# All routing steps to the slots ahead of block 0's recurrence on VectorE, with the orders of TensorE and ScalarE around them

**Trace summary.** One profiled execution on the slowest core, in us unless ns is written; L12 is line 12 of the kernel. 1 busy time (PEld: TensorE's weight loads), 2 busy tenths in 40 slices (PEclk: granted clock), 3 DMA queues, 4 the chain that ended last, 5 costly groups with the idle time before them and its releaser, 6 DMA issues.

```text
span 396.4 us, 7598 instructions
## 1 busy us (share of the span) xinstructions
PE 347.9 (88%) x2246; PEld 316.1 (80%) x2247; DVE 248.5 (63%) x596; ACT 225.6 (57%) x487; POOL 187.1 (47%) x184
## 2 busy tenths in 40 slices
PE   2895759999899998299999999999999998997792
PEld 2784548878788886299999999999999987877682
DVE  5958789696978969045545545555555459587323
ACT  2899363757668594055555555555555465784540
POOL 6000007787887878224444444444444459213331
PEclk9878797999999999589999999999999999999978
DMA  8999500114131331302212221222222029955938
GB/s 229 302 241 213 99 0 16 48 42 120 47 113 42 82 104 47 74 22 68 69 54 66 68 64 56 67 67 55 65 67 67 34 36 156 115 79 83 173 46 154
DMA packets 53780, 35.16 MB, mean 89 GB/s; under 512 B 5600, under 2 KB 51472, under 8 KB 53760
## 3 DMA queue, kind: packets, MB, share of 16 engines
q1 hardware_dynamic: 36480, 19.44, 21.0%
q0 software_dynamic: 16464, 14.95, 18.6%
q10 hardware_dynamic: 816, 0.52, 0.4%
HBM read 19.16 MB, written 15.74 MB: 88 GB/s over the span
## 4 chain that ended last, share of the span: by engine, by line
PE 49%; POOL 20%; DVE 11%; ACT 9%; issue 7%; DMA 2%; ACTq 0%; DVEq 0%; SPq 0%
POOL slots L472 20%; PE pair L795 12%; PE pair L778 6%; PE pair L786 6%; PE pair L780 6%; PE pair L779 6%; PE turned L760 2%; PE bytok L639 2%; PE bytok L677 2%; DVE state L1192 2%; ACT xn L874 2%; DMA rec_room<-in_L_attn_w_a_dram 1%; PE pair L539 1%; PE pair L541 1%; PE pair L540 1%
## 5 line engine op out<-in xcount | busy, mean ns | idle before, releaser
L472 POOL DMA_INDIRECT slots<-xn,slot_i x64 | 79.9, 1248 | 73.0 <-DVE slot_i L1346 53.9
L495 POOL DMA_INDIRECT moved<-state,room x71 | 68.3, 961 | 91.2 <-DVE state L1538 91.2
L1530 DVE TENSOR_TENSOR act_e<-rec_room,pair 128x352 f32<-128x352 f32 x71 | 37.0, 521 | 46.4 <-ACT rec_room L1044 46.4
L795 PE MATMUL pair<-wd_sb,rec_room 128*128 x426 | 59.1, 275 | 0.7 <-ACT rec_room L1048 0.7
L795 PEld LDWEIGHTS pair<-wd_sb,rec_room 128*128 128x128 f32 x426 | 56.4, 191 | 0.9 <-issue 0.9
L1048 ACT ACTIVATE rec_room<-pair 128x384 f32<-128x384 f32 x71 | 34.9, 492 | 37.6 <-PE pair L786 37.5
L778 PE MATMUL pair<-up_hi,part_hi 128*128 x142 | 52.7, 371 | 0.0
L1044 ACT ACTIVATE rec_room<-pair 128x352 f32<-128x352 f32 x71 | 33.0, 465 | 33.1 <-PE pair L780 31.9
L780 PE MATMUL pair<-up_hi,part_lo 128*128 x142 | 46.5, 328 | 0.0
L779 PE MATMUL pair<-up_lo,part_hi 128*128 x142 | 46.2, 325 | 0.0
L956 ACT ACTIVATE act_room<-pair 128x512 f32<-128x512 f32 (+1 forms) x48 | 28.7, 598 | 29.7 <-PE pair L541 28.7
(11 more groups left out here) (167 smaller groups left out, 745.7 us busy)
## 6 DMA issues: line engine op xcount, KB each, us to landing
room<-slots SPq DMA_DIRECT2D x71, 65.0 KB, 1.8
slots<-results SPq DMA_DIRECT2D x10, 455.0 KB, 9.6
results<-moved POOLq DMA_DIRECT2D x16, 256.0 KB, 6.7
room<-in_L_attn_x_dram SPq DMA_DIRECT2D x9, 256.0 KB, 4.5
out_dram<-results SPq DMA_DIRECT2D x8, 256.0 KB, 2.9
results<-in_L_attn_x_dram POOLq DMA_DIRECT2D x7, 256.0 KB, 5.8
results<-in_L_ffn_Wg_dram SPq DMA_DIRECT2D x8, 176.0 KB, 2.7
results<-in_L_ffn_Wu_dram SPq DMA_DIRECT2D x8, 176.0 KB, 3.1
```

Source lines behind the costliest of these rows:

```text
L472: pool.indirect_dma_start(slots, bass.IndirectOffsetOnAxis(ap=slot_i[:, c, t : t + 1], axis=0), xn[:, t, 0:ROW], None).then_inc(scattered[ ...
L495: pool.indirect_dma_start(moved, bass.IndirectOffsetOnAxis(ap=x_tile[:, t % RING, P : P + 1].bitcast(I32), axis=0), y_tile[:, t % 4, :], N ...
L795: last = pe.matmul(pair[2][:, 1, 0:P], actT[:, j % 2, c * P : (c + 1) * P], wd_flat[:, bass.ds(e * (EC * P) + c * P, P)], start=(c == 0), ...
L1530: dve.tensor_tensor(act_e[:, j % 2, 0:I], silu_e[:, j % 2, :], pair[j % 2][:, 1, 0:I], ALU.mult).then_inc(e_act_done, 1)
```

**Timings so far.**

| what | value |
|---|---|
| time, median of 3 runs | 398.62 us |
| the profiled execution: time, span | 398.18 us, 396.4 us |
| busy share of the span: PE, DVE, ACT, POOL | 88%, 63%, 57%, 47% |
| the chain that ended last: POOL scatter (L472), PE in all | 20%, 49% |
| scatter to the slots (L472): count, busy, mean of one | 64, 79.9 us, 1248 ns |
| first scatter starts, last one ends | 60.86 us, 161.67 us |
| `project` of blocks 0, 1, 2 starts on PE | 39.41, 69.92, 91.65 us |
| one routing operation on DVE: 128x256, 128x8 | about 0.41, 0.17 us |

**Reference program.**

```python
def reference(x, ln1, ln2, w_in, w_gate, a_param, w_a, w_out, w_mlp_gate, w_mlp_up, w_mlp_down,
              gate_w, Wg, Wu, Wd, Sg, Su, Sd):              # x: (4, 1024, 128) f32
    xn = layernorm(x)                                       # per token, 128 channels
    # branch s: gated recurrence (256 channels) and an MLP (512)
    h = rmsnorm(xn, ln1)
    x_in = h @ w_in.T
    gate = sigmoid(h @ w_gate.T)
    a = sigmoid(a_param + x_in @ w_a.T)
    # over time: state = a * state + sqrt(1 - a*a + 1e-8) * x_in
    y = gate * hawk_scan(x_in, a)
    r = xn + y @ w_out.T
    h2 = rmsnorm(r, ln2)
    s = r + (silu(h2 @ w_mlp_gate.T) * (h2 @ w_mlp_up.T)) @ w_mlp_down.T
    # branch g: mixture of 8 experts (128 -> 352 -> 128), 2 for each token, and a shared one (176)
    logits = xn @ gate_w
    top_v, top_i = top_k(logits, 2)
    top_p = softmax(top_v)
    experts = sum over the two choices of top_p * ((silu(xn @ Wg[e]) * (xn @ Wu[e])) @ Wd[e])
    shared = (silu(xn @ Sg) * (xn @ Su)) @ Sd
    return x + s * silu(experts + shared)
```

**Modification.** All steps to the slots are put together on VectorE, ahead of `make_feed(0)`, `scan(0)` and `make_y(0)`; only the three operations of decay, square and rest of block 0 stand between the groups. Each step is followed at once by its wait. TensorE runs all the logits before block 0's first products, transposes `h` of block 0 later, and counts the ranks at the end of its opening, in another PSUM bank (`bytok`). ScalarE takes all the router's transposes before block 0's activations; one of its normalisations goes to VectorE. The last steps, which find each tile's expert, stand inside block 0, which now uses the common `run_block`. The same is computed. The removed helpers of the routing chain, which did the same operations one by one, are left out here.

```diff
                 every = chosen[:, :, :].rearrange("p e t -> p (e t)")
                 pe.wait_ge(chosen_done, 1)
-                pe.wait_ge(hT_lo_done, 2)
-                pe.matmul(turned[:, 0 : E * NT], below[:, :], every, start=True, stop=True)
-                pe.matmul(turned[:, E * NT :], ones[:, :], every, start=True, stop=True).then_inc(ranks_done, 1)
+                pe.matmul(bytok[:, 0 : E * NT], below[:, :], every, start=True, stop=True)
+                pe.matmul(bytok[:, E * NT :], ones[:, :], every, start=True, stop=True).then_inc(ranks_done, 1)
 
...
             turn_x(0)
-            turn_h(0)
             turn_x(1)
             for b in range(NB):
                 logits(b)
                 if b + 2 < NB:
                     turn_x(b + 2)
-                if b == 2:
-                    pe.wait_ge(w_lo_done, 2)
-                    pe.wait_ge(hT_lo_done, 1)
-                    rec_pair(0)
                 if b == 3:
-                    rec_pair(1)
-                if b == 5:
-                    pe.wait_ge(out_loaded, 32)
-                    pe.wait_ge(t_decay_done, 1)
-                    turn_weights(banks[0], columns(raw_out, RC)).then_inc(wT_done, 1)
-                    turn_weights(banks[1], columns(raw_down, IC)).then_inc(wT_done, 1)
-                if b == 6:
-                    pe.wait_ge(mlp_loaded, 32)
-                    pe.wait_ge(x_in_done, 1)
-                    turn_weights(banks[2], [raw_mlp[:, c, :] for c in range(IC)]).then_inc(wT_done, 1)
-                    turn_weights(banks[3], [raw_mlp[:, IC + c, :] for c in range(IC)]).then_inc(wT_done, 1)
+                    turn_h(0)
+            pe.wait_ge(w_lo_done, 2)
+            pe.wait_ge(hT_lo_done, 1)
+            rec_pair(0)
+            rec_pair(1)
+            pe.wait_ge(out_loaded, 32)
+            pe.wait_ge(t_decay_done, 1)
+            turn_weights(banks[0], columns(raw_out, RC)).then_inc(wT_done, 1)
+            turn_weights(banks[1], columns(raw_down, IC)).then_inc(wT_done, 1)
             pe.wait_ge(router_xT_taken, NB)
             rec_chunk(2, 0)
             pe.wait_ge(logits_taken, 1)
             rec_chunk(2, 1).then_inc(pair_done, 1)
             turn_h(1)
+            pe.wait_ge(mlp_loaded, 32)
+            pe.wait_ge(x_in_done, 1)
+            turn_weights(banks[2], [raw_mlp[:, c, :] for c in range(IC)]).then_inc(wT_done, 1)
+            turn_weights(banks[3], [raw_mlp[:, IC + c, :] for c in range(IC)]).then_inc(wT_done, 1)
+            rank_tokens()
             pe.wait_ge(wT_taken, 1)
+            pe.wait_ge(ranks_taken, 1)
             run_block(0, before=0)
...
             take_x(0)
-            h_hi(0)
             normalise(2)
             take_x(1)
             normalise(3)
             root_of_variance(2)
             take_x(2)
-            normalise(4)
+            root_of_mean_square(1)
             take_x(3)
             root_of_variance(3)
             normalise(5)
+            h_hi(0)
             take_x(4)
-            root_of_mean_square(1)
             normalise(7)
-
+            take_x(5)
+            take_x(6)
+            take_x(7)
...
             rec_decay(0, 0)
-            take_x(5)
             rec_x_in(0)
-            take_x(6)
-            take_x(7)
+            act.wait_ge(wT_done, 4)
+            take(wout_t[:, :, :], pair[0][:, 0, 0:REC], 0.5).then_inc(wT_taken, 1)
+            take(wdown_t[:, :, :], pair[0][:, 1, :]).then_inc(wT_taken, 1)
+            rec_gate(0)
+            act.wait_ge(wT_done, 6)
+            weight_hi(2, pair[1][:, 0, :], ln2)
+            weight_hi(3, pair[1][:, 1, :], ln2)
+            h_hi(1)
+            act.wait_ge(gap_done, 1)
+            act.activation(egap[:, :], gap[:, :], ACT.Exp).then_inc(egap_done, 1)
             act.wait_ge(shared_loaded, 16 * 6)
             act.activation(sh_hi[:, :], raw_shared[:, :], ACT.Copy).then_inc(sh_hi_done, 1)
-            block_x_hi(0)
             rec_root(0)
             root_of_mean_square(2)
             root_of_mean_square(3)
-            act.wait_ge(wT_done, 4)
-            take(wout_t[:, :, :], pair[0][:, 0, 0:REC], 0.5).then_inc(wT_taken, 1)
-            rec_gate(0)
-            h_hi(1)
-            take(wdown_t[:, :, :], pair[0][:, 1, :]).then_inc(wT_taken, 1)
-            act.wait_ge(wT_done, 6)
-            weight_hi(2, pair[1][:, 0, :], ln2)
-            weight_hi(3, pair[1][:, 1, :], ln2)
-
-            def experts_gap():
-                act.wait_ge(gap_done, 1)
-                act.activation(egap[:, :], gap[:, :], ACT.Exp).then_inc(egap_done, 1)
-
-            run_block(0, first=1)
+            run_block(0)
...
+            def done(ins):
 
                 step[0] += 1
                 ins.then_inc(route_step, 1)
                 dve.wait_ge(route_step, step[0])
+
+            def best_of(values, top, one_hot):
+
+                done(dve.tensor_reduce(top, values, AX.X, ALU.max))
+                done(dve.tensor_tensor(scratch[:, :, :], values, each(top), ALU.is_equal))
+                done(dve.tensor_tensor(scratch[:, :, :], scratch[:, :, :], rank_of[:, :, :], ALU.mult))
+                done(dve.tensor_reduce(best[:, :], scratch[:, :, :], AX.X, ALU.max))
+                done(dve.tensor_tensor(one_hot, scratch[:, :, :], each(best[:, :]), ALU.is_equal))
...
+            def choose_first():
+                dve.wait_ge(consts_ready, 6)
                 dve.wait_ge(logits_taken, 1)
+                best_of(logit[:, :, :], m1[:, :], first[:, :, :])
+                done(dve.scalar_tensor_tensor(out=logit[:, :, :], in0=first[:, :, :], scalar=-BIG, in1=logit[:, :, :],
+                                              op0=ALU.mult, op1=ALU.add))
...
+            def choose_second():
+                best_of(logit[:, :, :], m2[:, :], second[:, :, :])
                 dve.tensor_tensor(chosen[:, :, :].rearrange("p e t -> p t e"), first[:, :, :], second[:, :, :],
                                   ALU.add).then_inc(chosen_done, 1)
                 dve.tensor_tensor(gap[:, :], m2[:, :], m1[:, :], ALU.subtract).then_inc(gap_done, 1)
...
+            def shares():
+
+                dve.wait_ge(egap_done, 1)
+                done(dve.tensor_scalar(esum[:, :], egap[:, :], 1.0, None, ALU.add))
+                done(dve.reciprocal(weight, esum[:, :]))
+                dve.tensor_tensor(p2[:, :], egap[:, :], weight, ALU.mult).then_inc(weights_ready, 1)
...
+            def place():
+
                 dve.wait_ge(ranks_done, 1)
+                done(dve.tensor_copy(flat(ranked[:, :, :]), bytok[:, :]))
+                dve.engine_nop().then_inc(ranks_taken, 1)
+
+                done(dve.tensor_reduce(total[:, :], count[:, :, :], AX.X, ALU.add))
+                done(dve.tensor_scalar(total_i[:, :], total[:, :], float(P - 1), None, ALU.add))
+                done(dve.tensor_scalar(tiles_i[:, :], total_i[:, :], 7, None, ALU.logical_shift_right))
+                done(dve.tensor_copy(tiles[:, :], tiles_i[:, :]))
+                done(dve.tensor_tensor_scan(tiles_to[:, :], ones[:, 0:E], tiles[:, :], 0.0, ALU.mult, ALU.add))
+                done(dve.tensor_tensor(tiles_from[:, :], tiles_to[:, :], tiles[:, :], ALU.subtract))
+                done(dve.tensor_scalar(steps[:, :, 0], tiles_from[:, :], float(P), None, ALU.mult))
+                done(dve.tensor_copy(steps[:, :, 1:], count[:, :, 0 : NT - 1]))
+                done(dve.tensor_tensor_scan(flat(offset[:, :, :]), flat(restart[:, :, :]), flat(steps[:, :, :]), 0.0,
+                                            ALU.mult, ALU.add))
...
+            def find_slots():
+                done(dve.tensor_tensor(slot[:, :, :], offset[:, :, :], ranks[:, :, :], ALU.add))
+                for c, one_hot in enumerate((first, second)):
+                    done(dve.tensor_tensor(scratch[:, :, :], one_hot[:, :, :],
+                                           slot[:, :, :].rearrange("p e t -> p t e"), ALU.mult))
+                    done(dve.tensor_reduce(slot_f[:, c, :], scratch[:, :, :], AX.X, ALU.add))
                 dve.tensor_copy(slot_i[:, :, :], slot_f[:, :, :]).then_inc(slots_known, 1)
...
+            def find_experts():
+
+                done(dve.tensor_tensor(passed[:, :, :], tile_no[:, :, :],
+                                       tiles_to[:, :].unsqueeze(1).to_broadcast([P, TILES, E]), ALU.is_ge))
+                done(dve.tensor_reduce(expert_f[:, :], passed[:, :, :], AX.X, ALU.add))
...
                 for f in late_gates:
                     gate(f)
+                if first:
+                    first()
                 mlp_product(b, 0)
                 if ahead:
...
              statistics(1)
             scales(0)
             normalise(0)
-            h_scales(0)
-            dve.wait_ge(r1_done, 1)
-            dve.wait_ge(xn_done[0], 1)
-            make_h(0)
             scales(1)
             normalise(1)
-            weight_lo(0, pair[0][:, 0, :], ln1)
-            weight_lo(1, pair[1][:, 1, 0:REC], ln1)
+            h_scales(0)
```

(109 more changed lines are left out.)

**Forecast.** The prediction took the later of GpSimd's scatter and TensorE's blocks 0 to 4 as the bound, with the blocks now last. Sum: 398.6 + 3.1 (later first tile) - 2.3 (clock in the experts) = 399.4 us, range 396.6 to 401.6 us.

**Outcome.** New time over old: 1.0218, so slower.

The changed kernel takes 408.03 us (median of 4 runs, 406.74 to 408.75) against 398.76 us before (4 runs): ratio 1.0218, 95% interval 1.0171 to 1.0264. It is slower, and the time lies outside the predicted range. The ratios leave out the few executions in a slower state, over 1.5% above the fastest of the same kernel, while the medians are of all executions. The profiled execution took 406.74 us with a span of 405.0 us, against 398.18 us and 396.4 us.

The account below looks back on a forecast made before the run.

Parts of the forecast that it names:

- two strands that meet at the expert tiles: At the expert tiles' start: GpSimd's scatter and TensorE's blocks 0 to 4 meet; the scatter ended last, TensorE idling 7.7 us.
- The scatter's gain is capped: Ahead of the first expert tile: an earlier scatter gains at most 7.7 us, and any delay of the blocks eats them.
- Slots known near 47 us: VectorE's routing chain: about 26 steps, some 12 us, plus block 0's 2.6 us; slots 13.5 us earlier than 60.5 us.
- The forecast's wait for the ranks: On VectorE's way from logits to slots: a wait included in reaching the slots near 47 us, its size not stated.
- All logits near 30.5 us: In the opening: all logits there near 30.5 us, 2.4 us earlier than before.
- No wait for the decay of block 0 in the sum: On VectorE ahead of the slots: decay, square and rest counted as 2.6 us, with no wait for the decay.
- y of block 0 near 54.2 us: Behind the slots: splits 2.6 us, then feed, scan and y 5 us; ready near 54.2 instead of 39.2, 15 us later.
- Block 0 from project to project 25.4 us: TensorE, from block 0's project to block 1's: 25.4 us instead of 30.5 us, with no routing steps in its way.
- Blocks 1 to 4 keep their period: TensorE's blocks 1 to 4: period unchanged, so TensorE is done near 167 us, 10 us later.
- The clock gives back 2.3 us in the experts: TensorE's first 5.7 us in the experts: clock 1.00 instead of 0.50 without the long idle time, saving some 2.3 us.
- The forecast's rival, block 0 at nearly the steady 21.8 us: Block 0 nearly at the steady 21.8 us: blocks end near 163.5 us, kernel about 396.5 us; chance of faster 0.28.

**Why the prediction was wrong.**

It said 399.4 us (396.6 to 401.6) with slower as the likeliest side; measured was 408.0 us. Slower was right, and so was the picture of two strands that meet at the expert tiles. The step that failed is the new opening: the logits were forecast 2.4 us earlier and came 3 us later, and no wait for the decay of block 0 stood in the sum. Through it the term for y of block 0, a delay of 15 us, was 7 us too small: it measured 22.0 us.

**Main cause of the measured outcome.** The expert tiles begin when both GpSimd's scatter and blocks 0 to 4 on TensorE are done, and in all eight profiled executions (before, changed, and six runs) the span ends 229.3 to 231.4 us behind the first tile. The change speeds up the first strand, which had at most 7.7 us to give (TensorE's wait for the first tile before), and holds back the second: the first product that needs y of block 0 starts at 61.43 us instead of 39.41 us, because VectorE works off the whole routing chain first and because that chain begins later. With the opening of before and the chain in one go that product started at 57.03 us and the kernel took 405.5 us, a ratio of 1.0206; with in addition the last steps of the chain moved behind y it started at 52.49 us and the kernel took 400.1 us, 1.0012, where the changed kernel beside it had 1.0237. With the new opening, moving those last steps alone made the slots 7.3 us later and still took the kernel to 404.1 us, 1.0180: in the changed kernel the slots could come that much later at no cost, and an earlier y was worth time.

**The scatter's gain is capped: right.** The last scatter starts at 145.40 us, 15 us earlier than before, and the first tile is 10.4 us later all the same.

**Slots known near 47 us: 53.8 us measured.** Most of the miss is the chain's late start (5.5 us). From the logits to the slots it took 17.8 us, where 16.5 us were forecast: 13.0 us routing steps (33 operations, where about 26 and 12 us were counted), 2.6 us block 0's decay, square and rest, as forecast, and 2.2 us a wait for the decay. The forecast's wait for the ranks, 1.9 us, did not occur.

**All logits near 30.5 us: the step that failed.** They were copied at 35.95 us, 3 us later than before, where 2.4 us earlier was forecast. Fewer products between the logits looked like time saved. Two things went against it. First, the clock: in the kernel before, those 128x512 products, done from 21.0 to 23.9 us, stood just ahead of the clock's return to 1.00 near 24 us; without them TensorE did transposes and 8-column products at 0.50 until 35.8 us, and the clock returned only at 39 us, among block 0's 128x512 products. Second, two waits of TensorE that the kernel before has not: for block 4's normalisation, which the change moved to VectorE behind the statistics of other blocks, and for the copy of block 4's transposes, which ScalarE had behind its copy of h:

```profile
21.83 1.11 PE L577 MATMUL bytok<-ident,xn 128*128 128x128 f32 x4 [2.59 <-DVE xn L1114]
...
27.43 1.88 PE L583 MATMUL pair<-raw_router,results 128*128 128x8 f32 x8 [1.18 <-ACT results L848]
```

The two traces can be set against each other from the end of block 2's logits to the copy of all of them: 12.6 us before, 16.7 us after. The same router work takes 11.9 us instead of 6.9 us (5.0 us more, the clock), the waits add 3.8 us and the transposes of h 1.1 us, and the products and weight transposes that went behind the logits take off 5.8 us. The stretch begins 1.0 us earlier, which leaves 3.05 us. This is an account and not an experiment: at full clock the waits would have been other ones. An experiment bears out that the clock weighs much: with extra 128x512 products put among the logits, the same router work took 8.3 us instead of 11.9 us. The extra products themselves took 6.2 us, so nothing was won; the logits came at 37.25 us and the kernel took 407.8 us. How the miss would divide between clock and waits if one alone were removed stays open.

**No wait for the decay of block 0 in the sum: wrong by 2.2 us.** The products now follow all the logits and run at the low clock, so the decay was there only at 41.3 us. Besides, ScalarE's table load stands behind its wait for these products, so its 1.28 us come on top:

```profile
38.76 1.28 ACT L907 ACT_TABLE_LOAD   x1 [5.42 <-PE pair L541]
40.05 1.27 ACT L907 ACTIVATE rec_room<-pair,ap_half 128x512 f32<-128x512 f32 x2
```

The Trainium skill, page "ScalarE: Activation LUTs", section "What ACT_TABLE_LOAD costs", gives about 1283 ns for one load; the trace agrees with 1.28 us.

**y of block 0 near 54.2 us: 61.3 us**, the sum of those two errors (5.5 + 2.2 us, less 0.6 us elsewhere). This is the mis-sized term. (Its own parts, 47 + 2.6 + 5 us, make 54.6 us.) **Block 0 from project to project 25.4 us: right**, 25.32 us. **Blocks 1 to 4 keep their period: right**, 65.46 us from the project of block 1 to that of block 4 in both kernels. **The clock gives back 2.3 us in the experts: right in kind**, 1.8 us in the profiled execution; but in a repeat of the changed kernel, where the clock fell to 0.76 and 0.67 in two stretches early in the experts, it was only 0.6 us. With y at its measured time, the same sum gives 399.4 + 7.1 + 0.5 = 407.0 us, against 406.7 us of the profiled execution and a median of 408.0 us.

The new opening, tried alone with the routing steps left interleaved, gave 410.1 us (1.0303): both strands then start 12 us later, and the first tile comes at 176.94 us, 1.6 us later than with the whole change. The forecast's rival, block 0 at nearly the steady 21.8 us, did not come about; by the forecast's own terms it would have given 399.4 - 3.6 = 395.8 us and not 396.5 us.

**What to carry to other kernels.**

Before putting a chain ahead of a block's work on an in-order engine, find the other strand that meets it and how long the meeting point waits. Here that was 7.7 us, and of the 22.0 us that y lost, block 0 gave back only 5.2 us. A chain of small dependent steps needs to be early only as far as its result has no slack: here its last steps could stand behind y. And a forecast must begin with when the chain can start, redone with the new order on every engine, the waits between them and TensorE's clock included.

**What the runs showed of the hardware.**

In a repeat of the changed kernel, unaltered, the profile gives the granted clock as 1.00 all through the opening, but its products are as long as at 0.50. The stretches, and then TensorE's timeline, both of the repeat:

```profile
32.00:36.00 4.00, 4.00 (x21) 4.00 (x21) 0.00 (x0) 0.60 (x1) 0.00 (x0) 1.00 1.24 205
36.00:40.00 4.00, 4.00 (x11) 3.23 (x11) 2.96 (x7) 0.90 (x1) 0.00 (x0) 1.00 1.26 183
```

```profile
37.54 0.63 PE L539 MATMUL pair<-hT_hi,w_hi 128*128 128x512 f32 x1
...
42.96 0.39 PE L541 MATMUL pair<-hT_lo,w_hi 128*128 128x512 f32 x1
```

The record of the clock can miss a fall; the length of equal products (0.63 or 0.39 us) tells the level (in the first profile of this kernel the same products took 0.63 us where the clock read 0.50, and 0.39 us at 1.00). The Trainium skill, page "TensorE: Matmul & The Clock Gate", section "Seeing it yourself", warns that the clock's events in a trace have been seen to be unreliable; this run agrees. The time at which the clock returned also differed between kernels with one and the same opening: 24 us in the kernel before, and 28.5 us in the one with the opening of before and the last routing steps behind y, whose logits were copied 1.6 us later than before.
